# Fewer mixing places in the last two batches, tiles of 25 tokens, and a last drain without Sinkhorn steps or mixing

### Which function is being tuned?

```python
x = x + xattn(layernorm(x), ctx)          # 8 heads of 64
# ffn, on the layer-normed x, per token; streams: 4 x 512
H_res = sinkhorn_log(H_res_logits)        # 50 iterations, 4 x 4
H_pre, H_post = softmax(H_pre_logits), softmax(H_post_logits)
H_res = (1.0 - g) * I + g * H_res
y = einsum('btnc,btn->btc', x_streams, H_pre) @ W_branch
x = x + einsum('btij,btjc->btic', H_res, x_streams) + einsum('btc,btn->btnc', y, H_post)
```

### What was edited?

A mixing tile holds 25 tokens rather than 24. In the last two batches (FIRST[LAST] on) mixing is put at one in four places rather than one in three, and at none from the place Q 14 of the last batch on. The Sinkhorn of the group before the last is put on places up to 15 ahead of the end (STEPS is 27) rather than up to 8. In the last batch's drain the transpose of the next query tile is issued ahead of the attention of the one before.

```diff
-    TOK = 24
+    TOK = 25
...
-        free = [place for place in order_of_places[starts[gr]:starts[gr + 1] - 8]
+        free = [place for place in order_of_places[starts[gr]:starts[gr + 1] - (8 if gr < LAST - 1 else STEPS - 12)]
                 if place[0] == "Q" and 5 <= place[2] < NT + 4 or place[0] == "B" and (place[2] >= 2 or place[2:] > (1, 1))
...
-        if place[0] != "Q" and place[2] == 0:
+        if place[0] != "Q" and place[2] == 0 or place[:2] == ("Q", NB - 1) and place[2] >= NT - 2:
             continue
         since += 1
-        if mixed < loaded and since >= PACE:
+        if mixed < loaded and since >= PACE + (place[1] >= FIRST[LAST]):
             put_mix(place)
             since = 0
...
+                    first = b == NB - 1 and i >= NT
+                    if 4 <= i < NT + 4 and first:
+                        query_transpose(b, i - 4)
                     if 5 <= i < NT + 5:
                         attention_out(b, i - 5)
                     if 10 <= i < NT and i % 2 == 0:
                         return_pair(b, (i - 10) // 2)
-                    if 4 <= i < NT + 4:
+                    if 4 <= i < NT + 4 and not first:
                         query_transpose(b, i - 4)
```

### What does the profiler show before the change?

The page is one execution under the profiler, slowest core; times in us unless marked ns, Lnnn a source line. Parts: engine busy times, 40 slices in busy tenths (PEclk is TensorE's granted clock), DMA queues, the critical chain, the costliest instruction groups (busy, mean ns, idle before and its releaser), DMA issues.

```text
span 2566.6 us, 35379 instructions
## 1 busy us (share of the span) xinstructions
PE 2413.9 (94%) x12004; PEld 1914.3 (75%) x12004; DVE 1726.8 (67%) x4114; ACT 1172.8 (46%) x2464; POOL 1094.4 (43%) x1107
## 2 busy tenths in 40 slices
PE   7999999999999999999999999999999999899774
PEld 6888878887878778787877778777778876777521
DVE  4454567676767557776776567667687756877786
ACT  4454444545354444545444454544445344453333
POOL 1635536172635427262543616245272633623410
PEclk9999999999999999999999999999999999999887
DMA  7112221313122432312213243343302233231376
GB/s 237 50 66 99 74 92 56 108 41 103 63 70 96 128 119 83 113 62 70 95 67 99 80 153 93 120 141 101 123 34 90 92 114 117 76 117 44 88 221 193
DMA packets 200145, 255.72 MB, mean 100 GB/s; under 512 B 43550, under 2 KB 109854, under 8 KB 199966
## 3 DMA queue, kind: packets, MB, share of 16 engines
q1 hardware_dynamic: 199966, 253.47, 31.3%
HBM read 177.53 MB, written 75.89 MB: 99 GB/s over the span
## 4 chain that ended last, share of the span: by engine, by line
PE 57%; DVE 20%; POOL 11%; issue 8%; ACT 3%; SPq 1%; DMA 1%; DVEq 0%; POOLq 0%; ACTq 0%
PE kc_bank L642 15%; PE big L701 7%; PE tb L743 4%; PE tb L757 3%; PE tb L628 3%; PE big L616 3%; PE big L618 3%; PE big L617 3%; POOL x_tr L1535 3%; DVE stats L889 3%; PE big L675 3%; PE big L677 2%; PE big L676 2%; PE tb L686 2%; POOL q_sb L1515 2%
## 5 line engine op out<-in xcount | busy, mean ns | idle before, releaser
L1254 ACT COPY turned<-tb 128x512 f32<-128x512 f32 x512 | 298.7, 587 | 755.3 <-PE tb L686 487.9
L701 PE MATMUL big<-merged,turned 128*128 128x256 f32 x2048 | 495.0, 385 | 36.3 <-ACT turned L1254 24.5
L642 PE MATMUL kc_bank<-ctxt,turned 128*128 128x256 f32 x2048 | 479.5, 380 | 3.0 <-DMA ctxt<-in_ctx_t 3.0
L701 PEld LDWEIGHTS big<-merged,turned 128*128 128x128 f32 x2048 | 385.8, 191 | 110.7 <-ACT turned L1254 19.4
L642 PEld LDWEIGHTS kc_bank<-ctxt,turned 128*128 128x128 f32 x2048 | 374.6, 191 | 54.6 <-issue 8.9
L1490 POOL TENSOR_TENSOR in_l<-x_sb,in_h 128x512 fp32r<-128x512 f32 x128 | 167.8, 1340 | 574.9 <-ACT in_h L1294 574.8
L1515 POOL TENSOR_TENSOR q_sb<-q_sb,qsum 128x1024 f32<-128x1024 f32 x128 | 243.8, 1904 | 274.4 <-DVE qsum L971 274.4
L980 DVE SCALAR_TENSOR_TENSOR on<-big,nrm,g_rows 128x256 f32<-128x256 f32 x256 | 111.9, 479 | 220.7 <-POOL nrm L1528 220.4
L616 PE MATMUL big<-in_h,wk_h 128*128 128x512 f32 x512 | 237.7, 464 | 15.4 <-DVE in_l L821 10.0
L675 PE MATMUL big<-wq_h,in_h 128*128 128x512 f32 x512 | 236.4, 462 | 10.9 <-DVE q_sb L959 10.4
L757 PE MATMUL tb<-mix_ld,mix_w 121*96 121x512 f32 (+2 forms) x324 | 187.9, 677 | 57.7 <-POOL mix_w L1497 28.0
(11 more groups left out here) (149 smaller groups left out, 4308.5 us busy)
## 6 DMA issues: line engine op xcount, KB each, us to landing
mix_ld<-streams SPq DMA_DIRECT2D x157, 240.0 KB
ctxt<-in_ctx_t SPq DMA_DIRECT2D x64, 512.0 KB, 4.0
x_sb<-in_x SPq DMA_DIRECT2D x64, 512.0 KB, 6.1
x_tr<-in_x_t SPq DMA_DIRECT2D x64, 512.0 KB, 6.6
streams<-x_sb SPq DMA_DIRECT2D x64, 512.0 KB, 3.1
stage<-in_ctx SPq DMA_DIRECT2D x60, 512.0 KB, 4.1
out<-mix_out SPq DMA_DIRECT2D x157, 192.0 KB, 2.2
streams<-y_sb SPq DMA_DIRECT2D x32, 256.0 KB, 2.0
```

What stands on the lines that cost most here:

```text
L642: t = nc.tensor.matmul(kc_bank[:, 0:C], turned[n % 3][:, j * P:(j + 1) * P], ctxt[:, nt, :], start=nt == 0, stop=nt == NT - 1)
L701: t = nc.tensor.matmul(big[2 + p % 2][:, half], turned[n % 3][:, dt * P:(dt + 1) * P], merged[:, dt, :], start=dt == 0, stop=dt == DT - 1)
L1254: nc.scalar.copy(turned[k % 3][:], tb[n % 2][:]).then_inc(s_tba, 1)
```

### How long did it take before?

| what | before |
|---|---|
| median of three runs | 2565.55 us |
| profiled execution, its own time / span | 2568.32 / 2566.6 us |
| mean granted TensorE clock | 0.982 |
| TensorE matmul busy | 2413.9 us (94%) |
| VectorE busy | 1726.8 us (67%) |
| ScalarE busy | 1172.8 us (46%) |
| GpSimd busy | 1094.4 us (43%) |
| mixing matmuls (L757), two records a tile | 324, 187.9 us busy |

### Did it help?

The edit cost 2.4% of the run time.

The change made the kernel slower: 2625.05 us (median of four runs, 2624.9 to 2626.2) against 2564.65 us for the kernel before measured beside it, a ratio of 1.0235 with a 95% interval of 1.0218 to 1.0251. The forecast was 2561 us. The profiled execution took 2624.96 us, with a span of 2623.2 us.

What follows compares the result with a forecast made beforehand. TensorE was taken to set the pace ahead of the tail, and loads and stores to bound the tail's mixing. Terms: 7.5 + 6 - 3 - 6.5 = 4 us less, 2561 us, range 2550 to 2572.

Steps and rivals of the forecast that it cites:

- eight more tiles in the tail: Tail mixing: about 57 tiles rather than 49 left there, eight more at about 1.8 us each, 14 us more.
- 4% larger tiles on nearly full queues: Tail mixing: each tile holds one token more, which adds some 2 us to the tail.
- 246 GB/s at a DMA share of 0.87: Tail: mixing beside the last group's Sinkhorn was taken to be bound by its loads and stores at this rate.
- tiles that leave the batches: Batches: some 15 mixing tiles leave, each costing TensorE 1.02 us, partly hidden; 7 to 8 us less.
- the emptier drain: Last batch's drain: loses Sinkhorn steps and mixing, earlier transposes close waits, eight matmuls may quicken; 6 us less.
- denser Sinkhorn places: Earlier query places of the last two batches: take the Sinkhorn steps moved out of the drain; 3 us more.
- the slack: Tail: extra mixing can first fill ScalarE's 9.2 us of waiting for VectorE, leaving about 6 to 7 us of cost.
- The strongest way to the other side: Tail: mixing gets no faster, Sinkhorn waits at every refresh; tail grows 16 us or more, time 2573 us.

### Why was the prediction wrong?

The main cause: a tile of 25 tokens loads 125 rows and stores 100, and these are spread over few of the 16 DMA engines, 5 and 10 by the divisors of the two numbers. A tile in the steady tail then takes 2.97 us rather than some 1.8, and the tail 172 us rather than 106.

- **A larger tile was priced by its bytes: it failed, and this is the step that decided.** The prediction gave eight more tiles in the tail about 1.8 us each and "4% larger tiles on nearly full queues" 2 us in all. Over the whole tail a tile took 3.02 us after and 2.08 us before; on 57 tiles that is 54 us where 2 were forecast. The other 12 of the tail's 66 us are the six tiles more that it held. With tiles of 25 tokens alone in the kernel before, it took 2605.02 us, 36.9 us more; with the new schedule and tiles of 24 tokens, 2570.7 us, which is 1.0014 (1.0004 to 1.0023) of the kernel before. The two together cost 60.4 us, more than their sum, since the schedule sends ten more of the slow tiles to the tail. The bytes don't decide: tiles of 23 tokens, the smallest, made 2682.75 us in one run.
- **What showed the cause.** The fullest engine, if the rows go to the largest number of engines up to 16 that divides them, has 30, 35 and 46 rows when a 24-token tile is loaded as 115 and 5 rows, a 25-token tile whole, and a 23-token tile whole. The tail's tiles took 2.46, 2.97 and 3.84 us: 82, 85 and 83 ns a row. Loading the 25-token tile as 120 and 5 rows, same bytes, took 40 us off (2585.29 us); loading the 24-token tile as 115 and 5 rows added 26 us to the kernel before (2592.27 against 2566.12 us). The Trainium skill states the dealing by divisors and the use of the lowest-numbered engines ("DMA: Bandwidth & Descriptors", "Why a DMA increments its semaphore by 16 and not by 1"); the traces agree, with the three rates above, though no single engine is seen in them. Within a tile the DMA share moved between 0.3 and 0.6 after the change, as 5 and 10 of 16 engines give (0.31 and 0.62).
- **A nearly full queue was read as bytes.** The prediction took the 246 GB/s at a DMA share of 0.87 as the mixing's bound. After the change the share in the steady tail was 0.46 at 156 GB/s, and the waits for DMA grew: ScalarE's for stores, 33.8 to 114.6 us. The share is a mean over 16 engines and does not show a few full ones. In the steady tail before, the queue that issues the transfers was close to its limit too: a tile's four issues back to back took 1.71 us, where a tile came every 1.83 us.
- **The batches came out nearly as forecast.** Forecast were 7.5 us for tiles that leave the batches and 6 us for the emptier drain, less 3 us for denser Sinkhorn places, 10.5 us in all; the batches ended 13 us earlier after the change and about 10 us earlier with the schedule alone. From the last query projection to the first mixing matmul of the tail it took 36.6 us before, 28.0 after the change and 26.7 with the schedule alone, so the drain gave 8.6 and 9.9 us. Ahead of it the change gained 4.1 us, and the schedule alone nothing (it was 0.5 us later). These are single profiled executions, and the two terms ahead of the drain were not tried apart. In the drain sixteen attention matmuls took 3.62 us at the higher clock level, where eight had taken 3.75 at the lower.
- **The number of tiles came out, the slack did not.** 57 tiles in the tail were forecast and 57 counted; before there were 51, not 49. Of ScalarE's 9.2 us of waiting for VectorE at the refreshes (the steps every ten iterations in which the Sinkhorn goes through ScalarE) the prediction spent nearly all on the extra tiles. With the schedule alone ten more tiles, 18 us at 1.8 each, lengthened the tail by 15 us, and VectorE then waited 14.5 us for ScalarE, against 3.4 us before. So even with the tile left at 24 tokens the 10 us gained in the batches were given back in the tail.
- **The strongest way to the other side** was named in the right place, mixing that makes the Sinkhorn wait at every refresh (VectorE did wait 55.3 us, five times), but at 16 us and from the number of tiles, where the tail grew by 66 us, 54 of them through the time of one tile.

### What carries over to other kernels?

Before the number of rows in a transfer is changed, look at its divisors: in this kernel one row group more or less cost far more than its bytes (2.97 us a tile with transfers of 125 and 100 rows and 3.84 with 115 and 92, against about 1.8 with 120 and 96). When waits for DMA grow while the mean DMA share falls, suspect an uneven spread, look at the share in slices shorter than a tile, and try it by cutting the same rows in another way. Work moved out of a bound stage into one that only looks slack should be priced at the rate of the stage that takes it: with the schedule alone, 10 us gained in the batches cost 15 us in the tail.

### What did the runs show of the hardware?

- A 2 KB row cost 82 to 85 ns on the fullest DMA engine, over three ways of cutting the tile (30, 35 and 46 rows by the supposed division), loads and stores adding up.
- The issuing queue needs about 0.37 us for each of these transfers back to back (2.21 us for six), so splitting a transfer to spread it soon met the limit of issuing here.
- In the slow tails the granted clock of TensorE stood at 0.50, the lower of its two levels (1.2 of 2.4 GHz), a tile's two matmuls taking 2.00 us rather than 1.07. After the change the fall came at the end of the drain: four matmuls of one kind took 0.66 us and then, at 2403.93 us, 1.09 us, behind idle times of 0.68 and 1.13 us. At 2.97 us a tile TensorE still waited about 0.97 us each time, so the lower clock did not set the pace.
